# A selective-scan kernel on one core: output projection issued two slots earlier on TensorE, one gate one slot later on VectorE

## The edit

Two constants that place work in slots. PE_OUT goes from 20 to 18: on TensorE, step_out of chunk c-1 is now issued behind the state sums of slot 18 and ahead of step_y of slot 19, where it was issued behind it. DVE_Y1 goes from 8 to 9: on VectorE, the y_gate of the second half of chunk c-1 is issued after scan 9, where it stood between the product of slot 8 and scan 9. The instructions and their waits stay the same ones.

```diff
--- before.py
+++ after.py
@@ -51,12 +51,12 @@
 HQ = 4
 NB = 2
 
-PE_XH, PE_Z, PE_DBL, PE_DT, PE_OUT = (1, 2), (3, 5), 7, 10, 20
+PE_XH, PE_Z, PE_DBL, PE_DT, PE_OUT = (1, 2), (3, 5), 7, 10, 18
 PE_CONV = (11, 12, 13)
 PE_Y, PE_GC, PE_VAR = 19, 24, 27
 ACT_XZ, ACT_DBL, ACT_SP, ACT_DT, ACT_OUT = 5, 9, (12, 13, 14), 17, 23
 ACT_CONV, ACT_GELU, ACT_SQ, ACT_RSTD = 18, 21, 26, 29
-DVE_NORM, DVE_Y1, DVE_DT, DVE_Y0, DVE_GATE = 0, 8, 16, 24, 23
+DVE_NORM, DVE_Y1, DVE_DT, DVE_Y0, DVE_GATE = 0, 9, 16, 24, 23
 GN_STATS, GN_SUM, GN_MOM, GN_RSTD, GN_SCALE, GN_SILU = 24, 25, 25, 27, 28, 29
 GN_ADD = {29: (0, 1, 2), 30: (3, 4, 5), 31: (6, 7)}
 
```

## The program it belongs to

```python
def _L0_conv_ref(x, ...):                      # x: (32, 128, 64, 64) float32
    ...                                        # per-image attention makes ch_att and a 3x3 depthwise kernel agg_w
    y = jax.vmap(dw)(xs, agg_w)
    y1 = jnp.einsum('bchw,oc->bohw', y, b1_w) + b1_b[None, :, None, None]
    y2 = jnp.einsum('bchw,oc->bohw', y, b2_w) + b2_b[None, :, None, None]
    g = jax.nn.gelu(y1, approximate=False) * y2
    mu = g.mean(axis=1, keepdims=True)
    var = g.var(axis=1, keepdims=True)
    gn = (g - mu) / jnp.sqrt(var + LN_EPS)
    gn = gn * ln_w[None, :, None, None] + ln_b[None, :, None, None]
    return x + gn

def _L1_conv_ref(x_hsi, ...):                  # a Mamba block over the 4096 pixels of each image
    ...
    def step(h, inp):
        dt_t, B_t, C_t, x_t = inp
        dA = jnp.exp(dt_t[..., None] * A)
        dBx = dt_t[..., None] * B_t[:, None, :] * x_t[..., None]
        h = dA * h + dBx
        y = jnp.einsum('bdn,bn->bd', h, C_t)
        return (h, y)
    ...
    y = _selective_scan(xh, dt, Bmat, Cmat, A, D)
    y = y * jax.nn.silu(z)
    return y @ W_out
    ...
    x = jax.nn.silu(_group_norm(x, gn_gamma, gn_beta))
    return x + x_hsi
```

## Where the time went without the edit

| | |
|---|---|
| median of 3 runs | 13901.91 us (13898.62 to 13908.18) |
| the profiled execution, its span | 13898.62 us, 13896.8 us |
| VectorE (DVE) busy | 13465.4 us (97%) |
| GpSimd (POOL) busy | 13246.3 us (95%) |
| ScalarE (ACT) busy | 12106.8 us (87%) |
| TensorE (PE) busy, mean granted clock | 10060.5 us (72%), 0.816 |
| DVE idle ahead of L903 (y_gate) for PE L451 | 31.0 us, 47 times, longest 10.2 us |
| DVE idle ahead of L933 (scan) for ACT L645 | 41.7 us, 131 times, longest 2.8 us |
| POOL idle ahead of L1047 for ACT L650 | 536.6 us, 317 times, longest 11.5 us |
| PE idle ahead of L377 (step_y) for ACT L570 | 1610.0 us, 256 times, longest 6.6 us |

### One profiled run, no edit

How to read it: one execution, slowest core, us unless ns; L and a number is a source line. 1 busy time by engine, 2 the same in 40 slices (tenths; PEclk the granted TensorE clock), 3 DMA queues, 4 the chain that set the end, 5 groups by cost and what they waited for, 6 DMA issues and landing times.

```text
span 13896.8 us, 171990 instructions
## 1 busy us (share of the span) xinstructions
PE 10060.5 (72%) x34752; PEld 2892.8 (21%) x34752; DVE 13465.4 (97%) x12084; ACT 12106.8 (87%) x24809; POOL 13246.3 (95%) x3076
## 2 busy tenths in 40 slices
PE   6777777777777777777777777777777777777776
PEld 1222222222222222222222222222222222222221
DVE  7999999999999999999999999999999999999999
ACT  7888888888888888888888888888898888888888
POOL 6999999999999999999999999999999999999999
PEclk8888888888888888888888888888887888888887
DMA  6666676666666666666666676666666666666665
GB/s 146 159 154 160 155 163 155 156 157 159 161 156 160 153 162 155 162 155 158 156 159 163 152 162 152 162 158 157 159 154 161 157 159 155 159 156 160 158 154 128
DMA packets 1195317, 2177.53 MB, mean 157 GB/s; under 512 B 152321, under 2 KB 161594, under 8 KB 1194042
## 3 DMA queue, kind: packets, MB, share of 16 engines
q1 hardware_dynamic: 1192762, 2164.07, 66.5%
q10 hardware_dynamic: 1280, 0.02, 0.0%
HBM read 1811.17 MB, written 352.32 MB: 156 GB/s over the span
## 4 chain that ended last, share of the span: by engine, by line
POOL 56%; issue 35%; DVE 4%; ACT 3%; PE 1%; POOLq 0%; ACTq 0%; DMA 0%; DVEq 0%; SPq 0%
POOL hq L1047 40%; POOL dbx L1037 16%; DVE hq L933 3%; ACT ps_a L631 1%; DVE dbx L916 1%; ACT dbx L645 0%; POOLq L1046 0%; PE ps_acc L451 0%; DVE pp L892 0%; ACT L591 0%; ACTq L543 0%; ACT xh L591 0%; PE pp L418 0%; ACT pp L663 0%; DVE o L958 0%
## 5 line engine op out<-in xcount | busy, mean ns | idle before, releaser
L1047 POOL TENSOR_TENSOR hq<-hq,c_rep 128x2048 f32<-128x2048 f32 x2048 | 9248.3, 4533 | 540.2 <-ACT carry L650 536.6
L933 DVE TENSOR_TENSOR_SCAN hq<-ps_a,dbx 128x512 f32<-128x512 f32 x8192 | 9442.3, 1207 | 194.4 <-issue 114.6
L631 ACT ACTIVATE ps_a<-dt_rep,A_neg 128x512 f32<-128x512 f32 x8192 | 5625.1, 687 | 1312.2 <-DVE hq L933 1252.9
L1037 POOL TENSOR_TENSOR dbx<-dtx_rep,b_rep 128x2048 f32<-128x2048 f32 (+1 forms) x1024 | 4080.5, 3985 | 88.8 <-DMA dtx_rep<-dtx_d 88.8
L645 ACT ACTIVATE dbx<-ps_a,dbx,carry 128x1 f32<-128x1 f32 x7168 | 2504.5, 349 | 249.9 <-POOL dbx L1037 150.9
L916 DVE TENSOR_TENSOR dbx<-dtx_rep,ps_b 128x2048 f32<-128x2048 f32 (+1 forms) x1280 | 2626.6, 2052 | 8.1 <-PE ps_b L439 7.6
L451 PE MATMUL ps_acc<-hq,dsum 128*32 128x512 f32 x16384 | 2323.2, 641 | 299.4 <-POOL hq L1047 299.4
L439 PE MATMUL ps_b<-dbl,bsel 41*128 41x512 f32 x2560 | 1589.0, 703 | 276.3 <-issue 192.2
L377 PE MATMUL pp<-sq,w_b1T 128*128 128x512 f32 x512 | 531.1, 1141 | 1610.0 <-ACT sq L570 1610.0
L395 PE MATMUL pp<-x,W_taps 128*128 128x512 f32 x768 | 687.5, 994 | 829.7 <-DVE x L887 536.2
L451 PEld LDWEIGHTS ps_acc<-hq,dsum 128*32 128x32 f32 x16384 | 355.9, 111 | 1869.1 <-issue 1056.6
(11 more groups left out here) (123 smaller groups left out, 10463.5 us busy)
## 6 DMA issues: line engine op xcount, KB each, us to landing
dtx_rep<-dtx_d SPq DMA_DIRECT2D x2048, 256.0 KB, 5.3
dt_rep<-dt_d SPq DMA_DIRECT2D x2048, 256.0 KB, 6.3
c_rep<-bc_d SPq DMA_DIRECT2D x1024, 256.0 KB, 4.7
xr<-in_x SPq DMA_DIRECT2D x704, 256.0 KB, 10.9
b_rep<-bc_d SPq DMA_DIRECT2D x2048, 64.0 KB, 5.4
dtx_d<-sp SPq DMA_DIRECT2D x256, 512.0 KB, 2.8
dt_d<-dt SPq DMA_DIRECT2D x256, 512.0 KB, 6.1
xin<-in_x SPq DMA_DIRECT2D x256, 256.0 KB, 10.2
```

The source lines that it names most:

```text
L631: A(ps_a[:, BANK[i], :], dt_rep[:, q // NQ, g, :], ACT.Exp, scale=A_neg[:, q // NQ, q % NQ, g:g + 1]).then_inc(exp_done, 1)
L933: v.tensor_tensor_scan(hq[:, q % HQ, g, :], ps_a[:, BANK[i], :], dbx[:, slot(q), g, :], 0.0, ALU.mult, ALU.add).then_inc(scan_done, 1)
L1037: g.tensor_tensor(dbx[:, slot(q), m:, :], dtx_rep[:, d, m:, :], b_rep[:, q % NQ // 2, :].unsqueeze(1).to_broadcast([P, DG - m, T]), ALU.mu ...
L1047: g.tensor_tensor(quad, quad, c_rep[:, c % 2, q % NQ, :].unsqueeze(1).to_broadcast([P, DG, T]), ALU.mult).then_inc(cmul_done, 1)
```

## Forecast, written ahead of the run

The prediction took VectorE, busy for 97% of the span, as the bound. Its terms, +250 us at slot 24, +35 us at scan 9 and -65 us of waits given back, summed to +220 us: 14120 us, range 13980 to 14240.

## Measured

Run time went up by 1.3%.

The changed kernel took 14089.81 us (median of 4 runs, 14086.54 to 14091.33) against 13905.05 us before: ratio 1.0133, 95% interval 1.0115 to 1.0150. It is 185 us slower.

A forecast was written before the change was run, and what follows sets the result against it.

The forecast's parts named there:

- VectorE pays for its idle time almost in full: On VectorE, busy for 97% of the span with GpSimd behind at 95%: a hole in its list is paid almost in full.
- The hole at scan 24, through TensorE's clock: At slot 24: slow passes end step_y 1.2 us later, VectorE idles about 1.0 us in some 250 chunks, +250 us.
- The hole at scan 9: At slot 9: y_gate behind the scan leaves up to 0.6 us open, taken as 0.15 us a chunk, +35 us.
- What comes back: VectorE's present waits: up to 31 us ahead of y_gate and 42 us for carries, together about -65 us.
- The sum: Over the whole kernel: all terms together make it +220 us slower, 14120 us.
- The forecast's rival: On TensorE: clock stays fast, eight passes at 0.6 us end at 7184.0, gelu not late, 13870 us; chance of faster 0.05.

## Afterwards

### Why the time came out near the forecast, and which steps didn't

The kernel became 185 us slower because each of the two moves makes VectorE, which is busy for 97% of the kernel's time, wait for ScalarE's carry. The scans' waits for the carry rose from 41.7 to 219.7 us. Idle time in VectorE's list is called a hole here. Summed over all chunks, the hole at slot 9 grew by 100.6 us, where y_gate no longer fills the time until the carry of scan 9 is there. The hole at slots 23 and 24 grew by 99.2 us (9.1 to 108.3), where TensorE now runs step_out and then step_y behind a long idle time, with the clock low, so that step_y, the gelu and the carry of scan 24 come late. With step_out moved alone the kernel took 146 us more; with y_gate moved alone it took 55 us more. Keeping TensorE at work in the full change, by matmuls with zero weights ahead of step_out, took 105 us back and left 2.3 us of idle time at slot 24.

**VectorE pays for its idle time almost in full: right for the whole change.** The span grew by 188.6 us, of which 169.8 us are idle time of VectorE (518.5 us against 348.7 us) and 18.8 us are busy time. For one hole it doesn't hold: the hole at slot 9 grew by 108 us with y_gate moved alone and the time by 55 us, as VectorE's other waits shrank.

**The hole at scan 24, through TensorE's clock: right mechanism, term too large.** The prediction said that step_out, put ahead of step_y, starts as soon as dt is there, that its passes (one MATMUL instruction each, two for every matmul of the program) come out of about 5 us of idle time and are slow, and that step_y, the gelu and the carry of scan 24 are late for that. The trace shows all of it. The windows view, three stretches of one chunk after (the busy us of TensorE, its weight loads, VectorE, ScalarE and GpSimd, then the granted clock, DMA share, GB/s): the idle stretch, step_out, and what follows it.

```profile
7219.50:7225.00 5.50, 0.17 (x4) 0.02 (x1) 5.46 (x6) 3.82 (x10) 5.50 (x2) 0.87 0.25 97
7225.00:7228.50 3.50, 3.49 (x4) 1.48 (x5) 3.50 (x4) 3.47 (x10) 3.50 (x2) 0.50 0.63 154
7228.50:7231.50 3.00, 3.00 (x9) 1.11 (x11) 3.00 (x3) 1.82 (x3) 3.00 (x1) 0.68 1.04 231
```

The granted clock is 0.50 while step_out runs, and still 0.68 in the mean while step_y does. With step_out moved alone and the idle time filled by matmuls with zero weights, the same three stretches read:

```profile
7150.10:7155.60 5.50, 3.92 (x40) 0.92 (x29) 5.46 (x6) 3.95 (x10) 5.50 (x2) 1.00 0.26 97
7155.60:7159.10 3.50, 3.46 (x8) 1.44 (x8) 3.50 (x4) 3.47 (x10) 3.50 (x2) 1.00 0.65 157
7159.10:7162.10 3.00, 2.32 (x11) 0.45 (x10) 3.00 (x3) 2.95 (x4) 3.00 (x1) 1.00 1.06 226
```

0.50 is the level of 1.2 GHz and 1.00 that of 2.4 GHz. The Trainium skill, page "TensorE: Matmul & The Clock Gate", section "What's actually happening", names these two levels and says that the clock goes by how busy TensorE has recently been; the trace agrees, with a median of 1.06 us for a pass of step_out after 5.3 us of idle time and 0.59 us once most of that time is filled. The Trainium skill's section "HAM oscillation — how this bites in real kernels" on the same page names idle gaps as the place where the clock falls; this case agrees, and the added matmuls shortened such a gap from 5.3 to 1.6 us.

The size was wrong. The prediction took 1.0 us of idle time in each of 250 chunks, +250 us; the change has 99 us more at slots 23 and 24. The step that failed took one chunk for all. The 6.4 us for the eight passes of step_y and step_out came from a single chunk of the kernel before, the fourth of its image, where they are slowest. In the mean over the second to eighth chunk of an image they took 6.0 us before and 5.8 us in the change. Step_y ended 7.7 to 8.1 us after the start of scan 17 before and 8.1 to 9.3 us after it in the change (means by place in the image), so it came 0.4 to 1.3 us late and not 1.2 us every time. The table load of ScalarE, which ends 8.3 us after scan 17, hides the first 0.2 to 0.3 us of that.

What came of it differs from chunk to chunk. In the third, fifth and seventh chunk of an image scan 24 stood for 0.8 to 0.9 us in the mean, close to the forecast, as the passes of step_y took 0.81 to 0.84 us. In the second, fourth, sixth and eighth it stood for 0.04 to 0.19 us, as they took 0.59 to 0.64 us. In the first chunk of an image, 32 in all, the scans take no carry and scan 24 didn't stand at all. In a sixth chunk after, the windows of step_out and step_y read:

```profile
7387.30:7390.80 3.50, 3.48 (x4) 1.50 (x5) 3.50 (x4) 3.47 (x10) 2.92 (x2) 0.50 0.63 153
7390.80:7393.80 3.00, 3.00 (x14) 0.86 (x13) 3.00 (x3) 2.74 (x4) 3.00 (x1) 0.99 1.00 218
```

Here the clock is high again (0.99) as soon as step_y runs, where it was 0.68 in the third chunk.

**The hole at scan 9: right mechanism, term too small.** The prediction saw that y_gate had filled the time in which ScalarE ended the carry of scan 9, up to 0.6 us, but wrote it down to 0.15 us a chunk (+35 us), as a later VectorE would let ScalarE get ahead. It didn't get ahead by that much: slot 9 holds 100.6 us more, 0.45 us in each of the 224 chunks whose scans take a carry. A silu cut from 512 columns to 1 on ScalarE, ahead of that carry and with y_gate moved alone, took 90.6 us of that hole away and 89 us of time. Why ScalarE can't use the time is read from the waits and the code and wasn't tested: its decays have three buffers and wait for earlier scans (1252.9 us of ScalarE's waits before, 1323.1 us after), so its lead stays tied to VectorE.

**What comes back: right in kind, close in size.** The prediction gave back 65 us of present waits. With both moves, slots 4, 8, 13 and 16 gave back 48 us (60.7 to 12.7) and slot 0 another 9 us.

**The sum** came out at +220 us against +185 us measured, and that it is so close is partly luck: 250 us stood for what measured 99, and 35 for what measured 101. VectorE's busy time (19 us), its idle time at slot 28 of the attention chunks (16 us) and that at slot 26 (11 us) grew as well, and the prediction had no term for them. The forecast's rival, a clock that stays high through the shorter idle time, failed on its condition: the idle time shrank only from about 6.3 to 5.3 us, and the clock was low after either.

**Left open.** Why the clock rises at an earlier pass of step_y in every second chunk, and why moving y_gate as well makes this hole smaller (108.3 us against 154.7 us with step_out alone), wasn't tested. With step_out moved alone no such change from chunk to chunk is seen: from the second to the eighth of an image each has 0.4 to 0.7 us of idle time at slots 23 and 24. That the whole cost of the late step_y passes through the gelu is read from the waits and the timeline. A run with step_out at slot 18 and the gelu one slot later, behind the carry of scan 24, was to test it; it put a new wait for the gelu on VectorE's gate (436.0 us in all), took 400 us more than the kernel before, and settles nothing on it.

### What to carry to other kernels

Where an engine is full, an instruction put one slot later is free only if the next one in its list is already fed; look in the timeline at what that next instruction waits for, and at how little it has in hand (here the carry was ready 0.04 to 0.06 us ahead of its scan at both places). Work on TensorE just behind a long idle time pays for the low clock, so what stands first there should be what nobody waits for; here step_y stood there too, but had time in hand, and with step_out put first it lost it. Take the length of such a stretch from its mean and its spread over many repeats, and not from one, and count in how many repeats the wait can occur at all.

### What the runs showed of the hardware that was not expected

- With step_out two slots earlier and y_gate in its old place, 16 matmuls a chunk with weights of zeros were put into TensorE's idle time. In the chunk looked at the granted clock stayed at 1.00 through them, through the 1.6 us of idle time still left and through step_out and step_y. TensorE's busy time grew from 10352 to 10830 us by them, and the kernel was 100 us faster than without. With y_gate moved too, 216 of the 1024 passes of step_out were slow (over 0.9 us) all the same.
- In the changed kernel, ScalarE's table load in front of the gelu (1.28 us, from 7228.98) ran before the gelu's own wait for TensorE (1.16 us, up to 7231.42), so an input that comes within the load costs nothing. In the kernel before it came 0.2 us ahead of the load's end.
